# A four-layer kernel's top-2 expert router: dispatch one-hots in 16 bits, expert choice spread over the router's groups, output bias added per block

## The edit

The two one-hot tiles and the tables that they are compared with become 16-bit floats, in unrolled code with fixed addresses and two sets of eight buffers instead of one. So that the numbers stay exact in 16 bits, the sum over 64 columns is split in four of 16, and the missing offset is added behind the loop. The count matmuls also run on 16-bit tiles. The choice of the two experts is made group by group inside the router's loop, one group behind the row norm, on 32 columns instead of 256. The tables of each block's expert are made behind the dispatch loop instead of ahead of it, and the gates behind the first four blocks. The gate-weighted bias (transposes, matmuls, copies, a final addition) is dropped; each block's expert bias is staged with its weights, and added where the block's result leaves PSUM.

```diff
@@ -113,7 +113,8 @@
     choices = 1 + P * np.arange(2 * NT)[None] + p[:, None]
     dispatch = np.concatenate([p[:, None] < p[None], np.ones((P, P)), np.tile(p, (P, 1)), choices,
-                               1 + 2 * TOK + P * np.arange(BLOCKS)[None] + p[:, None]], 1)
+                               1 + 2 * TOK + P * np.arange(BLOCKS)[None] + p[:, None],
+                               1 + P * (np.arange(2 * NT) % 16)[None] + p[:, None], np.tile(16 * P * np.arange(4), (P, 1))], 1)
     f = np.float32
     return {
         "small": small.astype(f),
...
-        top_b2 = sb("top_b2", [NE, P])
+        top_b2 = sb("top_b2", [P, NE, P])
...
-        bias_sums = qT_all
+        b2_now = k_slots[:, 1, :].rearrange("p (k n) -> p k n", k=4)
...
-        row_hot = xT[:, 0:2, :].rearrange("p u (k n) -> p (u k) n", n=P)
-        block_hot = rows512[:, 6:8, :].rearrange("p u n -> p (u n)")[:, 0:8 * BLOCKS].rearrange("p (k n) -> p k n", k=8)
+        small16 = ret[:].rearrange("p u n -> p (u n)").bitcast(F16)[:, 1024:2048]
+        iota16, before16, ones16, mask16 = [small16[:, a:b] for a, b in ((0, 128), (128, 256), (256, 384), (384, 640))]
+        row_hot = [rows512[:, u, :].bitcast(F16).rearrange("p (k n) -> p k n", k=8) for u in range(2)]
+        block_hot = [x.rearrange("p u n -> p (u n)").bitcast(F16)[:, 0:8 * BLOCKS].rearrange("p (k n) -> p k n", k=8)
+                     for x in (ret[:], v_sb[:])]
...
-        choice_f, is_empty = [halves[j][:, 0:BLOCKS] for j in range(2)]
-        choice_of, token_of = [halves[j][:, 128:128 + BLOCKS].bitcast(U32) for j in range(2)]
+        choice_parts = rows512[:, 3, 0:4 * BLOCKS].rearrange("p (g b) -> p g b", g=4)
...
-            load("rest", top_b2[:], w["L1_ffn_b2"])
+            load("rest", top_b2[:].rearrange("p e n -> p (e n)"),
+                 w["L1_ffn_b2"].rearrange("e n -> (e n)").unsqueeze(0).to_broadcast([P, NE * P]))
...
-            pe.wait_ge(route_ok, 1)
-            nc.tensor.matmul(ps_rank, before_in_tile, mask, start=True, stop=True)
-            nc.tensor.matmul(ps_total, all_ones, mask, start=True, stop=True).then_inc(rank_ps, 1)
-            pe.wait_ge(route_ok, 2)
-            for g in range(NG):
-                u = g % 2
-                pe.wait_ge(gate_T, after(g - 1))
-                for j in range(4):
-                    t = nc.tensor.transpose(ps_gT[:, P * j:P * (j + 1)], gates[:, 4 * g + j, :], ident)
-                t.then_inc(gate_t, 1)
-                for i in range(NE * g, NE * (g + 1)):
-                    pe.wait_ge(hot_ok, after(i))
-                    nc.tensor.matmul(ps_token, row_hot[:, i % 8, :], block_hot[:, i % 8, :], start=i == 0,
-                                     stop=i == 2 * NT - 1).then_inc(hot_used, 1)
-                pe.wait_ge(gate_T, after(g))
-                pe.wait_ge(gate_kept, after(g - 1))
-                for j in range(4):
-                    m = nc.tensor.matmul(ps_gb[:, P * j:P * (j + 1)], gatesT[:, u, P * j:P * (j + 1)], top_b2[:],
-                                         start=True, stop=True)
-                m.then_inc(gate_b, 1)
+            pe.wait_ge(route_ok, 3 + 2 * NG)
+            nc.tensor.matmul(ps_total, ones16, mask16, start=True, stop=True).then_inc(rank_ps, 1)
+            nc.tensor.matmul(ps_rank, before16, mask16, start=True, stop=True).then_inc(rank_ps, 1)
+            for i in range(2 * NT):
+                pe.wait_ge(hot_ok, after(i))
+                nc.tensor.matmul(ps_token[:, i // 16, :], row_hot[i // 8 % 2][:, i % 8, :], block_hot[i // 8 % 2][:, i % 8, :],
+                                 start=i % 16 == 0, stop=i % 16 == 15).then_inc(hot_used, 1)
...
-            act.wait_ge(shift_ok, 1)
+            act.wait_ge(shift_ok, NG)
...
+            def top_begin(g):
+                ln_begin(dve, x_tiles(g // 2, g % 2), LN_TOP + g, g % 2)
+            def top_end(g):
+                dve.wait_ge(t4_ps, after(T4_TOP + g - 2))
+                if g >= 2:
+                    dve.wait_ge(y_out[g % 2], 16 * (g // 2))
+                ln_end(dve, x_tiles(g // 2, g % 2), quarters(xn[:, g % 2, :]), LN_TOP + g, g % 2)
+            def over(ap):
+                return ap.unsqueeze(2).to_broadcast([P, ap.shape[1], NE])
+            def first_of(values, top, out, key):
+                step(nc.vector.tensor_tensor(out, values, over(top), ALU.is_equal))
+                step(nc.vector.tensor_tensor(out, out, order.unsqueeze(1).to_broadcast([P, 4, NE]), ALU.mult))
+                step(nc.vector.tensor_reduce(key, out, AX.X, ALU.max))
+                step(nc.vector.tensor_tensor(out, out, over(key), ALU.is_equal))
+            def choose(g):
+                dve.wait_ge(logit_ps, after(g))
+                tiles = slice(4 * g, 4 * g + 4)
+                values, first, other, low = [x[:, tiles, :] for x in (logits, route[:, 0], route[:, 1], route[:, 2])]
+                second, both = [by_tile(x)[:, tiles, :] for x in (second_hot, mask)]
+                top, next_top, key = [peak[:, j, tiles] for j in (0, 1, 3)]
+                nc.vector.tensor_tensor(values, ps_logit.rearrange("p (t e) -> p t e", e=NE),
                                         rb2[:].unsqueeze(1).to_broadcast([P, 4, NE]), ALU.add).then_inc(logit_sb, 1)
...
+                dve.wait_ge(logit_sb, after(g))
+                step(nc.vector.tensor_reduce(top, values, AX.X, ALU.max))
+                nc.vector.tensor_tensor(low, values, over(top), ALU.subtract).then_inc(shift_ok, 1)
+                first_of(values, top, first, key)
+                step(nc.vector.scalar_tensor_tensor(other, first, -3e38, values, ALU.mult, ALU.add))
+                step(nc.vector.tensor_reduce(next_top, other, AX.X, ALU.max))
+                first_of(other, next_top, second, key)
+                nc.vector.tensor_tensor(both, second, first, ALU.add).then_inc(route_ok, 1)
+                nc.vector.tensor_tensor(by_tile(mask16)[:, tiles, :], second, first, ALU.add).then_inc(route_ok, 1)
+            for x, y in ((iota16, iota), (before16, before_in_tile), (ones16, all_ones)):
+                nc.vector.tensor_copy(x, y).then_inc(route_ok, 1)
+            top_begin(0)
+            top_begin(1)
+            top_end(0)
+            top_begin(2)
+            top_end(1)
+            for g in range(NG):
+                if g + 2 < NG:
+                    top_end(g + 2)
+                if g + 3 < NG:
+                    top_begin(g + 3)
+                if g:
+                    choose(g - 1)
+            choose(NG - 1)
...
+            step(nc.vector.memset(product, 0.0))
             dve.wait_ge(rank_ps, 1)
-            begin(nc.vector.memset(product, 0.0))
...
+            dve.wait_ge(rank_ps, 2)
             step(nc.vector.tensor_tensor(by_expert(slot_of), by_expert(slot_of),
                                          by_tile(ps_rank).rearrange("p t e -> p e t"), ALU.add))
             for c, hot in enumerate((route[:, 0], by_tile(second_hot))):
-                for values, sums in ((by_expert(slot_of).rearrange("p e t -> p t e"), slot_f), (gates[:], top_gates)):
-                    step(nc.vector.tensor_tensor(by_tile(product), hot, values, ALU.mult))
-                    step(nc.vector.tensor_reduce(sums[:, NT * c:NT * (c + 1)], by_tile(product), AX.X, ALU.add))
+                step(nc.vector.tensor_tensor(by_tile(product), hot, by_expert(slot_of).rearrange("p e t -> p t e"), ALU.mult))
+                step(nc.vector.tensor_reduce(slot_f[:, NT * c:NT * (c + 1)], by_tile(product), AX.X, ALU.add))
             step(nc.vector.tensor_copy(top_slots, slot_f))
             begin(nc.vector.tensor_scalar(row_i, top_slots, P - 1, None, ALU.bitwise_and))
             step(nc.vector.tensor_scalar(block_i, top_slots, 7, None, ALU.logical_shift_right))
             begin(nc.vector.tensor_copy(slot_row, row_i))
             step(nc.vector.tensor_copy(slot_block, block_i))
+            dve.wait_ge(route_ok, 3)
+            for i in range(2 * NT):
+                h, k = i // 8 % 2, i % 8
+                if i >= 16:
+                    dve.wait_ge(hot_used, after(i - 16))
+                nc.vector.tensor_scalar(row_hot[h][:, k, :], iota16, slot_row[:, i:i + 1], None, ALU.is_equal)
+                nc.vector.tensor_scalar(block_hot[h][:, k, :], iota16[:, 0:BLOCKS], slot_block[:, i:i + 1],
+                                        near_id[:, i:i + 1], ALU.is_equal, ALU.mult).then_inc(hot_ok, 1)
             step(nc.vector.tensor_tensor(ended, block_ends.unsqueeze(1).to_broadcast([P, BLOCKS, NE]),
                                          iota[:, 0:BLOCKS].unsqueeze(2).to_broadcast([P, BLOCKS, NE]), ALU.is_le))
             step(nc.vector.tensor_reduce(expert_f, ended, AX.X, ALU.add))
             step(nc.vector.tensor_scalar(expert_of, expert_f, float(NE - 1), None, ALU.min))
-            with dve.Fori(0, 2 * NT // 8) as h:
-                for k in range(8):
-                    i = 8 * h + k
-                    dve.wait_ge(hot_used, after(i - 8))
```

(53 more changed lines are left out.)

## What the kernel has to compute

```python
    x = x + _L1_ffn_ref(_layernorm(x, axis=-1), L1_ffn_rw1, ...)
...
        score = jax.nn.relu(xf @ rw1 + rb1) @ rw2 + rb2
        _, topi = jax.lax.top_k(score, TOP_K)
        mask = jnp.zeros(score.shape, bool).at[jnp.arange(T)[:, None], topi].set(True)
        gate = jax.nn.softmax(jnp.where(mask, score, -jnp.inf), axis=-1)
        out = jnp.zeros_like(xf)
        for e in range(N_EXPERTS):
            h = jax.nn.relu(xf @ W1[e] + b1[e])
            y = h @ W2[e] + b2[e]
            out = out + gate[:, e:e + 1] * y
```

## The kernel as it stood

| | before |
|---|---|
| median of 3 runs (lowest to highest) | 1285.87 us (1281.1 to 1288.46) |
| the profiled execution: its own time, span | 1285.6 us, 1283.9 us |
| DVE, PE, POOL, ACT busy, share of the span | 64%, 60%, 50%, 41% |
| DVE one-hots of the dispatch loop (L1731, L1732), 64 each | 18.1 us and 19.9 us, mean 283 and 311 ns |
| PE matmul of the one-hots (L968), 128 records | 28.4 us, mean 416 ns |
| PE bias matmul in that loop (L973), 64 records | 16.6 us, mean 436 ns |
| POOL gather (L1923) and scatter (L1933) of the blocks, 72 each | 79.3 us and 71.6 us, mean 1102 and 994 ns |
| granted PE clock, 1000 to 1040 us (the loop) and 1080 to 1250 us (the blocks) | 0.50 and 1.00 |

### Its profile

The page is one execution under the profiler, slowest core; times in us unless marked ns, Lnnn a source line. Parts: engine busy times, 40 slices in busy tenths (PEclk is TensorE's granted clock), DMA queues, the critical chain, the costliest instruction groups (busy, mean ns, idle before and its releaser), DMA issues.

```text
span 1283.9 us, 16351 instructions
## 1 busy us (share of the span) xinstructions
PE 773.4 (60%) x4119; PEld 532.3 (41%) x4119; DVE 816.5 (64%) x2345; ACT 521.2 (41%) x1133; POOL 645.5 (50%) x668
## 2 busy tenths in 40 slices
PE   3558888886674100003488276776675788778770
PEld 1124344433343100003356254555332778777760
DVE  2898988897633188888323388999324644444437
ACT  3347666665466100000133047777332114444440
POOL 1899999999844000000576423444210017777770
PEclk9779999999786555555599689997887559999995
DMA  2956555644100600000510300000100001111117
GB/s 94 217 128 157 131 115 125 148 110 88 66 1 20 168 0 0 0 0 0 162 46 33 88 1 1 1 1 1 33 25 9 1 11 43 47 49 48 48 48 198
DMA packets 68044, 79.00 MB, mean 62 GB/s; under 512 B 7400, under 2 KB 42608, under 8 KB 67984
## 3 DMA queue, kind: packets, MB, share of 16 engines
q1 hardware_dynamic: 61328, 64.66, 20.6%
q0 software_dynamic: 6656, 13.64, 3.5%
HBM read 31.16 MB, written 13.57 MB: 35 GB/s over the span
## 4 chain that ended last, share of the span: by engine, by line
POOL 34%; issue 21%; DVE 18%; PE 17%; ACT 4%; DMA 4%; SPq 1%; DVEq 1%; POOLq 0%; ACTq 0%
POOL x_rows L1923 6%; POOL top_d L1933 5%; POOL decays L1824 4%; DVE hid L1621 4%; POOL arena L1824 3%; POOL arena L1815 3%; POOL R L1828 3%; POOL norm_rs L1803 3%; PE ps L919 3%; PE ps L968 2%; POOL R L1876 2%; POOL moe_d L1893 2%; DVE X L1778 1%; POOL rstd L477 1%; PE ps L815 1%
## 5 line engine op out<-in xcount | busy, mean ns | idle before, releaser
L1923 POOL DMA_INDIRECT x_rows<-y_d,hid x72 | 79.3, 1102 | 113.1 <-DVE hid L1741 91.5
L1876 POOL DMA_INDIRECT R<-tokens_d,routed_token x32 | 31.1, 972 | 208.9 <-DVE routed_token L1548 200.0
L800 PE MATMUL ps<-digits,count 128*128 128x16 f16 x56 | 10.9, 195 | 141.9 <-DVE xT L1477 141.9
L1125 ACT ACTIVATE xT<-ps,vectors 128x512 f32<-128x512 f32 x8 | 6.2, 776 | 221.0 <-PE ps L825 221.0
L1338 DVE TENSOR_TENSOR_SCAN decay_rows<-ps,decay_rows,arena 128x512 f32<-128x512 f32 x64 | 81.1, 1269 | 15.0 <-POOL arena L1815 15.0
L1040 ACT ACTIVATE xn<-R,norm_nb,norm_rs 128x128 f32<-128x128 f32 x160 | 64.8, 481 | 58.0 <-POOL norm_nb L1807 58.0
L1621 DVE RECIPROCAL hid<-hid 128x512 f32<-128x512 f32 (+3 forms) x32 | 83.1, 2619 | 7.5 <-ACT hid L1175 7.2
L1907 POOL TENSOR_TENSOR hid<-hid 128x512 f32<-128x512 f32 (+3 forms) x48 | 47.9, 998 | 77.9 <-DVE hid L1621 51.3
L1338 DVE TENSOR_TENSOR_SCAN decay_rows<-ps,arena 128x512 f32<-128x512 f32 x64 | 77.3, 1208 | 13.2 <-POOL arena L1815 13.2
L1933 POOL DMA_INDIRECT top_d<-x_rows,hid x72 | 71.6, 994 | 28.0 <-issue 20.4
L1234 ACT ACTIVATE hid<-ps,k_slots 128x128 f32<-128x128 f32 x288 | 81.9, 374 | 2.6 <-PE ps L990 2.6
(11 more groups left out here) (266 smaller groups left out, 2103.8 us busy)
## 6 DMA issues: line engine op xcount, KB each, us to landing
moe_w<-v_sb SPq DMA_DIRECT2D x128, 256.0 KB, 5.0
X<-in_L_attn_x_dram SPq DMA_DIRECT2D x4, 512.0 KB, 6.4
moe_w<-in_L_ffn_w_dram SPq DMA_DIRECT2D x8, 256.0 KB, 4.7
moe_w<-in_L_ffn_w_dram SPq DMA_DIRECT2D x1, 2048.0 KB, 9.9
tokens_d<-R SPq DMA_DIRECT2D x1, 2048.0 KB, 8.7
decay_rows<-in_L_ffn_W_dram SPq DMA_DIRECT2D x1, 2048.0 KB, 10.4
R<-moe_d SPq DMA_DIRECT2D x4, 512.0 KB, 6.1
y_d<-xn SPq DMA_DIRECT2D x8, 256.0 KB, 2.3
```

Of the source, the lines that this page charges most:

```text
L1923: nc.gpsimd.indirect_dma_start(out=block_x[:, b % 4, :], out_offset=None, in_=y_d, in_offset=bass.IndirectOffsetOnAxis(ap=token_of[:, b:b ...
```

## Timing with the edit

The edit saved 4.0% of the run time.

The changed kernel takes 1234.12 us (median of 4 runs, 1232.23 to 1235.97) against 1286.48 us for the kernel before beside it: a ratio of 0.9599, 95% interval 0.9566 to 0.9633. It is faster by 52 us, inside the forecast range of 1230 to 1257 us; the forecast sum was 42 us.

A forecast was written before the change was run, and what follows sets the result against it. Four stretches of the fourth layer were taken to stand one behind another, with POOL pacing the blocks. Gains of 8, 8, 23 and 5.5 us make 44.5, less 2 for the gates, about 42: 1244 us, range 1230 to 1257.

The forecast's parts named there:

- dispatch term: Dispatch, first one-hot to copy of the sum: 48.2 us, one-hots at 22 us in 16 bits, 3 us added; gain 23 us.
- router term: Router: PE's 8.1 us wait for row norms behind the previous group's logits should go; gain 8 us.
- Choice, slots and end: After router: choice 8.5 to 4.5 us, gate products and tables leave, gain 8 us; end: no bias additions, 5.5 us.
- forecast loss in the blocks: Blocks: the gates behind the first four blocks may cost 2 us; VectorE's extra bias copy fits below POOL's pace.
- strongest contrary case: Blocks: extra bias copy slows POOL or block chain 0.6 us in each of 72 blocks, about 1287 us; slower 0.02.

## Review

### Why the prediction was right, and where its sum was short

The forecast was 1244 us, 42 us less than before; measured were 1234.12 us, 52 us less.

**The main cause is that two waits between PE and VectorE went.** Of 53.4 us of span, 21.7 us came from the dispatch stage, where VectorE had waited for PE, which did one-hot and bias matmuls one behind another, and 15.0 us from the router, where PE had waited for row norms that VectorE queued behind the previous group's logits. The rest is 9.1 us of VectorE work shortened or moved off the chain between router and dispatch, 5.2 us of bias additions at the end, and 2.4 us of small differences ahead of the router and in the blocks. The sum of the terms was 10.9 us short: 7.0 us in the router, 3.8 us in the blocks, and small differences.

**The dispatch term (forecast 23 us, measured 21.7 us) was right in size and cause.** The kernel before spent 6.27 us of PE on each of eight groups of one-hots, where VectorE needed 3.4 us to write one. The forecast named both burdens, the 32-bit passes and the bias matmuls, without parting them. The runs part them, and the shares don't add up: the loop, from the first one-hot to VectorE's first instruction behind the last, fell from 48.2 to 28.8 us with only the bias taken out, to 29.3 us with only the 16 bits, and to 23.8 us with the whole change. Either one alone brings PE down to about VectorE's pace (3.5 us of PE a group without the bias, 3.7 us with the 16 bits), so the second has little left to give. Of the 5.0 us from 28.8 to 23.8, 3.3 us are the 16 bits: with 32-bit one-hots put back into the changed kernel the loop took 27.1 us. The other 1.7 us came with what else differs, the unrolled code, the second set of buffers, and the place of the sum's copy, which had waited 0.82 us for PE right behind the loop; no run parts these.

**16 bits made VectorE little faster.** The forecast put 0.35 us per pair by estimate; 0.37 us was measured, against 0.42 us with 32-bit one-hots in the same unrolled code. There a 128x128 comparison took 277 ns, and in 16 bits it took 245 ns; the 128x72 one with two scalars took 309 and 294 ns. The Trainium skill, "VectorE: DVE Perf Modes", in its perf-mode tier table, has a tensor_scalar of 2,048 elements go from 1227 ns in 32 bits to 693 ns in 16. A sixteenth of that step, for 128 elements, is 33 ns, an estimate from that table; the trace agrees, with 32 ns.

**The router term was the one that was mis-sized: 8 us forecast, 15.0 us measured.** The 8.1 us of waits for the norms did go, but the forecast held PE's speed fixed. In the kernel before the granted clock was 0.66 in the two stretches of 10 us that hold the two slow groups (936 to 946 and 956 to 966 us): a share of the time at 1.2 GHz, the rest at 2.4. In those groups the eight hidden matmuls (by the router's first weight) took 5.2 instead of 3.7 us, and the eight parts matmuls (by its second) 1.94 instead of 1.06 us. Together with the transposes ahead of them (0.96 and 0.99 us against 0.63) that is 5.4 us. The first group's matmuls took 6.68 us before and 5.09 us after, 1.6 us that no part of the change explains: with the old order and only the bias moved, they took 5.28 us.

With the order of norm and logits alone exchanged in the kernel before, the router took 61.5 us, no group behind the first took more than 3.70 us for its hidden matmuls, and the time fell by 17 us. With the old order kept, and only the bias moved or only the 16 bits put in, two groups took 5.6 to 6.3 us again. All three traces with the old order hold two such slow groups, all three with the new order none. So the waits and the fallen clock go together. The Trainium skill, "TensorE: Matmul & The Clock Gate", section "What's actually happening", says that the low clock is the default and that activity releases it. In the router the trace agrees: in the kernel before the two slow groups stand behind waits of 2.05 and 1.63 us for the norm. Not each such wait was followed by a slow group: three, of 1.33 to 1.54 us, were not, and with only the bias moved a slow group stood behind one of 1.54 us. So the runs show the two together, not when the clock falls.

**Choice, slots and end were right.** The choice of the last group took 3.6 us to the counts' copy, where 4.5 us were forecast: its 15 operations took 3.1 us, about the 0.2 us each that the forecast put, and the copy came 0.6 us behind them, where the forecast had left 1.5 us for the count matmuls. The slot work took 7.1 us (7.4 us forecast). The end gave 5.2 us, and the run with only the bias moved gave 4.9 us there. The forecast counted eight bias additions; the first of them, at 1249.82 us, ran before VectorE's wait for the results (to 1256.43 us), so seven stood on the chain.

**The forecast loss in the blocks did not come.** It put 2 us for the gates behind the first four blocks, and its strongest contrary case was 0.6 us in each of 72 blocks for the extra bias copy. The stage took 199.4 us before and 197.6 us after; in the two runs that left the blocks unchanged (order alone, 16 bits alone) it took 197.9 and 198.4 us, so the 1.8 us cannot be put down to the change. What POOL waited for in the blocks of the changed kernel (total us, times, longest; the first row is the wait ahead of them):

```profile
POOL x_rows L1905 <- DVE decays L1714: 60.1, 1, 60.1
POOL x_rows L1905 <- issue: 21.6, 71, 0.3
POOL top_d L1915 <- issue: 19.5, 64, 0.3
POOL top_d L1915 <- DVE x_rows L1735: 9.0, 8, 4.7
```

POOL issues a gather and a scatter per block back to back; the waits for VectorE's results sum to 9.0 us after against 7.6 us in the kernel before, 8.5 and 8.9 us in the two runs with unchanged blocks. Behind the gates stands one wait of 1.08 us, which the run with 32-bit one-hots put back shows too and no run without the gates there; the bias copies cost no wait that can be seen.

### What to carry to other kernels

Where two burdens stand on one engine and the next engine is close behind, either alone can move the limit there; price them together, not as a sum, and keep the cheaper one if only one is wanted. When an in-order engine feeds two consumers, put the operand that the other engine waits for ahead of the result that nobody waits for yet: here a new order alone took 14.8 us off the stage. A wait that goes from PE can return more than its own length, since the matmuls behind it may have run at half clock; compare the durations of equal matmuls across groups before summing waits.

### What the runs showed of the hardware

A PE that the profile shows as busy need not be at full clock: in the dispatch loop of the kernel before PE's records cover 47.55 of 48 us, and the granted clock was 0.50 throughout; with the bias out and 32-bit one-hots kept they cover 28.00 of 28 us, at 0.50 as well. In the changed kernel's router they cover 32.77 of the 40 us from 916 to 956 us, at 1.00. The Trainium skill, "TensorE: Matmul & The Clock Gate", section "What's actually happening", by which activity releases the clock, does not by itself account for the loop; no run here shows why.
